# Row statistics and normalisation of an FFN tile spread over slots 2 to 6 of the tile two before

## What was changed

Statistics of the four row groups of the tile two ahead go from slot 6 to slots 2 and 3, two groups in each. Mean, variance, deviation and shift go from slot 6 to slot 4. The four ScalarE activations that write `xn` go from slot 0 of the tile just ahead of the use to slots 5 and 6 of the tile before that slot, two in each. Tile 1 gets its statistics before the first slot.

```diff
-    def statistics(self, dve, x1, x1_in, turn):
+    def statistics(self, dve, x1, x1_in, turn, rows=None):
         dve.wait_ge(x1_in, DMA * turn)
-        for s in range(self.CT):
+        for s in range(self.CT) if rows is None else rows:
             dve.bn_stats(self.stats[:, s, :], x1[:, s, :]).then_inc(self.stat, 1)
...
 # gpsimd, slot(u)
-                t = tile_due(u, 6, 2)
+                t = tile_due(u, 4, 2)
                 if t is not None:
                     norm.deviation(pool, t + 1)
                     shift_rows(t + 1)
...
 # scalar
-            def normalise(t):
+            def normalise(t, half):
                 act.wait_ge(S["shift_ready"], t)
                 wait(act, S["xT_psum"], 2 * t)
-                for s in range(CT):
+                for s in range(half * CT // 2, (half + 1) * CT // 2):
                     last = act.activation(norm.xn[:, s, :], x1_sb[t % XB][:, s, :], ACT.Identity,
                                           bias=shift[:, s:s + 1], scale=norm.rstd[:, s:s + 1])
-                last.then_inc(norm.xn_ready, 1)
+                if half == 1:
+                    last.then_inc(norm.xn_ready, 1)
...
                 second_upper(u + Z2)
-                t = tile_due(u, 0, 1)
-                if t is not None and u >= 0:
-                    normalise(t)
+                for i in range(2):
+                    t = tile_due(u, 5 + i, 2)
+                    if t is not None:
+                        normalise(t, i)
...
 # vector, slot(u)
-                t = tile_due(u, 6, 2)
-                if t is not None:
-                    norm.statistics(dve, x1_sb[t % XB], x1_in[t % XB], t // XB + 1)
+                for i in range(2):
+                    t = tile_due(u, 2 + i, 2)
+                    if t is not None:
+                        norm.statistics(dve, x1_sb[t % XB], x1_in[t % XB], t // XB + 1, range(2 * i, 2 * i + 2))
...
-                t = tile_due(u, 6, 2)
+                t = tile_due(u, 4, 2)
                 if t is not None:
                     norm.mean_var(dve, t + 1, False)
...
             for d, acc in enumerate((turn, z_ps[:, 2, :])):
                 lower_x(acc, 0, d)
+            norm.statistics(dve, x1_sb[1], x1_in[1], 1)
             slot(-Z1)
```

## The program it belongs to

```python
x = x + gnn(_layernorm(x), adj, W, a)           # 16 x 1024 nodes, 256 features
# FFN: 8 experts, each a three-layer net of width 256
def ffn(x):                                     # x is _layernorm of the rows above
    feat = jnp.mean(x, axis=0)
    w = softmax(feat @ Wr + br, axis=-1)
    h = relu(bn1(einsum('bfd,edh->bfeh', x, W1) + b1))
    h = relu(bn2(einsum('bfeh,ehk->bfek', h, W2) + b2))
    y = einsum('bfeh,ehd->bfed', h, Wo) + bo
    return einsum('bfed,fe->bfd', y, w)
x = x + ffn(_layernorm(x))
```

## The kernel as it stood

| | before |
|---|---|
| device time, median of 3 | 2927.73 us (2926.43 to 2928.63) |
| profiled execution: its own time / its span | 2927.11 us / 2925.3 us |
| TensorE busy | 2812.7 us (96%) |
| VectorE busy | 2414.9 us (83%) |
| ScalarE busy | 2141.2 us (73%) |
| GpSimd busy | 703.6 us (24%) |
| granted TensorE clock, mean | 0.993 of full speed |
| chain that ended last: ScalarE `ffn_xn`, line 1131 | 2% |

### Its profile

One profiled execution on the slowest core, in us unless ns is written; L12 is line 12 of the kernel. 1 busy time (PEld: TensorE's weight loads), 2 busy tenths in 40 slices (PEclk: granted clock), 3 DMA queues, 4 the chain that ended last, 5 costly groups with the idle time before them and its releaser, 6 DMA issues.

```text
span 2925.3 us, 48929 instructions
## 1 busy us (share of the span) xinstructions
PE 2812.7 (96%) x17110; PEld 2478.9 (85%) x17110; DVE 2414.9 (83%) x3528; ACT 2141.2 (73%) x3035; POOL 703.6 (24%) x985
## 2 busy tenths in 40 slices
PE   7999999998889999999999999999999999999998
PEld 7989899998678888888888888888888888888887
DVE  7999999996678888888888888888888888888887
ACT  6889888887666676677776676677677777677665
POOL 5888888887100000000000000000000000000000
PEclk9999999999999999999999999999999999999999
DMA  4444444442445455545455445455455445445544
GB/s 145 155 158 152 151 158 151 148 154 93 124 147 156 151 165 159 150 164 160 146 159 160 150 156 160 147 165 160 153 160 160 148 157 161 152 153 161 150 156 136
DMA packets 159980, 445.25 MB, mean 152 GB/s; under 512 B 16016, under 2 KB 73784, under 8 KB 159808
## 3 DMA queue, kind: packets, MB, share of 16 engines
q1 hardware_dynamic: 159808, 442.96, 48.5%
HBM read 401.97 MB, written 40.93 MB: 151 GB/s over the span
## 4 chain that ended last, share of the span: by engine, by line
PE 70%; ACT 3%; DVE 2%; issue 1%; DMA 0%; ACTq 0%; DVEq 0%
PE z_ps L52 16%; PE z_ps L53 16%; PE z_ps L54 16%; PE m_ps L1019 7%; PE m_ps L1021 7%; PE m_ps L1022 7%; ACT ffn_xn L1131 2%; PE turn_ps L994 1%; PE turn_ps L1002 1%; DVE h_lo L1287 1%; DVE h_sums L1294 0%; DVE h_lo L1299 0%; ACT wo_ops L1170 0%; ACT h_hi L1163 0%; PE m_ps L1036 0%
## 5 line engine op out<-in xcount | busy, mean ns | idle before, releaser
L1149 ACT ACTIVATE h<-z_ps,bn_shift,bn_scale 128x512 f32<-128x512 f32 x1024 | 755.7, 775 | 615.0 <-PE z_ps L54 580.3
L1287 DVE TENSOR_TENSOR h_lo<-h_sums,h_hi 128x1792 fp32r<-128x1792 f32 x256 | 518.5, 2026 | 205.6 <-ACT h_hi L1163 202.4
L1019 PE MATMUL m_ps<-h_hi,wo_ops 128*128 128x256 f32 x1792 | 514.5, 287 | 4.0 <-DVE h_lo L1287 4.0
L1022 PE MATMUL m_ps<-h_hi,wo_ops 128*128 128x256 f32 x1792 | 503.9, 281 | 0.0
L1021 PE MATMUL m_ps<-h_lo,wo_ops 128*128 128x256 f32 x1792 | 503.6, 281 | 0.0
L1163 ACT ACTIVATE h_hi<-h_sums 128x1792 fp32r<-128x1792 f32 x256 | 435.4, 1701 | 43.7 <-DVE h_sums L1310 34.0
L86 POOL TENSOR_TENSOR ffn_vareps<-ffn_mv,ln_eps 128x4 f32<-128x4 f32 x32 | 6.4, 199 | 1888.5 <-DVE ffn_mv L80 1888.5
L1294 DVE TENSOR_TENSOR h_sums<-h,gate_row 128x1024 f32<-128x1024 f32 x256 | 313.8, 1226 | 146.9 <-ACT h L1149 127.0
L52 PE MATMUL z_ps<-h_hi,w_hi 128*128 128x512 f32 x1024 | 406.4, 397 | 12.0 <-DVE h_lo L1299 12.0
L52 PE MATMUL z_ps<-xT_hi,w_hi 128*128 128x512 f32 x1024 | 406.6, 397 | 2.3 <-ACT h L1149 1.4
L53 PE MATMUL z_ps<-xT_lo,w_hi 128*128 128x512 f32 x1024 | 405.5, 396 | 0.0
(11 more groups left out here) (149 smaller groups left out, 5485.4 us busy)
## 6 DMA issues: line engine op xcount, KB each, us to landing
wo_ops<-wo_scratch SPq DMA_DIRECT2D x248, 896.0 KB, 6.4
adj_sb<-in_adj SPq DMA_DIRECT2D x128, 512.0 KB, 3.5
gate_row<-w_scratch SPq DMA_DIRECT2D x256, 256.0 KB, 4.6
x_sb<-in_x SPq DMA_DIRECT2D x64, 256.0 KB, 2.8
x_scratch<-x_sb SPq DMA_DIRECT2D x128, 128.0 KB, 1.8
ffn_x<-x_scratch SPq DMA_DIRECT2D x32, 512.0 KB, 7.8
out<-ffn_x SPq DMA_DIRECT2D x31, 512.0 KB, 8.0
wo_scratch<-wo_ops SPq DMA_DIRECT2D x8, 896.0 KB, 4.2
```

The source lines that it names most:

```text
L1019: pe.matmul(m_at(q), w_hi, x_hi[:, x, :], start=e == 0 and q in OPENERS, stop=False, skip_group_check=True)
L1022: done = pe.matmul(m_at(q), w_lo, x_hi[:, x, :], start=False, stop=e == E - 1, skip_group_check=True)
L1149: return act.activation(dst, src, ACT.Relu, bias=bn_shift[layer][:, col], scale=bn_scale[layer][:, col])
L1287: dve.tensor_tensor(h2_lo[s % 2][:, :, :], g2[:, 1:8, :], bits(h2_hi[s % 2][:, :, :]), ALU.subtract) \
```

## Expected

TensorE was taken as the FFN block's limit, waiting once a tile for `xn`. Net 0.85 us a tile, or 26 us, plus 1 us in the first tile: 2927.7 - 27 = 2901 us, range 2891 to 2916.

## Timing with the edit

The edit saved 1.1% of the run time.

| | before | after |
|---|---|---|
| device time, median | 2927.68 us (2926.43 to 2928.63, 4 runs) | 2893.84 us (2892.45 to 2895.14, 4 runs) |
| ratio after / before, 95% interval | | 0.9886 (0.987 to 0.9901) |
| profiled execution: its own time / span | 2927.11 / 2925.3 us | 2895.14 / 2893.3 us |
| TensorE busy | 2812.7 us (96%) | 2811.0 us (97%) |
| ScalarE busy | 2141.2 us (73%) | 2134.3 us (74%) |

The kernel is 33.8 us faster, by the ratio 1.1%. No engine's busy time changed by more than 7 us, so the gain is idle time of TensorE, whose share went from 96 to 97%.

The account below looks back on a forecast made before the run.

Parts of the forecast that it names:

- The wait costs 1.06 us a tile, and goes: FFN block: TensorE's wait for `xn` before the transposes, a 1.06 us gap, goes in 31 tiles, 33 us at most.
- The halves of 1.03 us may come back as new waits, 0.2 us in the typical tile: Slots 6 and 7: two `xn` pieces delay ReLUs about 1.8 us against 1.48 slack; perhaps 0.2 us a tile returns.
- VectorE's statistics are only moved: On VectorE, the statistics (1.4 us) change place only; no work is removed.
- The first tile gains 1 us: First tile: a late load could hold VectorE, but one long wait goes; put at 1 us of gain.

## Afterwards

### Why the prediction was right, and where its terms were off

The main cause is as predicted: TensorE waited in each of 31 tiles for ScalarE's four `xn` activations, which stood in the slot just before the transposes; two slots earlier they are ready in time, and nothing replaces the wait. With the activations alone put back to slot 0 the kernel took 2930.6 us and the wait was there again (30.1 us in 31 waits); so all of the 33.8 us hang on where these activations stand.

- *The wait costs 1.06 us a tile, and goes.* It went. From ScalarE's copy of the products in slot 7 to the same copy one tile later, the mean of 30 tiles, a tile became shorter by 67.45 - 66.29 = 1.16 us, somewhat more than the gap. Part of the rest is that TensorE starts slowly after a wait: from the first transpose to the next product it took 1525.44 - 1525.03 = 0.41 us before and 1514.91 - 1514.56 = 0.35 us after.
- *The halves of 1.03 us may come back as new waits, 0.2 us in the typical tile.* This is the step that failed, in its size: nothing came back. The prediction put the delay of the ReLUs at about 1.8 us, without saying from what, against a slack of 1.48. Measured, the slack went from 1.48 to 0.20 us, a delay of 1.28 us. This holds beyond the one tile: in 15 tiles read in each trace, every second one, the slack was 1.48 or 1.49 us before, and after it 0.19 or 0.20 in 13 of them and 0.05 or 0.06 in two. The halves were absorbed in part because ScalarE had been waiting for TensorE there. One such wait, of 0.24 us, in slot 6 of the trace before:

```profile
1504.77 1.70 ACT L1163 ACTIVATE h_hi<-h_sums 128x1792 fp32r<-128x1792 f32 x1
1506.38 1.43 ACT L1149 ACTIVATE h<-z_ps,bn_shift,bn_scale 128x512 f32<-128x512 f32 x2
1508.05 0.78 ACT L1149 ACTIVATE h<-z_ps,bn_shift,bn_scale 128x512 f32<-128x512 f32 x1 [0.24 <-PE z_ps L54]
...
1510.31 0.40 PE L52 MATMUL z_ps<-xT_hi,w_hi 128*128 128x512 f32 x1
```

The high part started 5.54 us before that matmul and 4.89 us after the change, so the first half added 0.65 us and the second the other 0.63. The mechanism is real, though. ScalarE and VectorE form a loop from slot to slot (high part, ReLUs, gating, low part, sums) that takes 7.81 us from slot 0 to slot 1, where no piece of `xn` stands (1520.79 - 1512.98 in the trace after), and TensorE's slot takes 8.06: the loop wins back about 0.25 us in a slot without a piece of `xn` and starts with some slack. With all four activations in slot 5 the ReLU came 0.2 us too late for its bank and the kernel took 2903.1 us; with all four in slot 5 and again in slot 6 it took 2952.1 us, with 43.9 us of waits for the ReLU. The change fits with 0.20 us to spare.
- *VectorE's statistics are only moved.* Right, within about 2 us. Run a second time in slot 6 they made the time 2.3 us longer (2896.1 us) and the profiled span 0.5 us, and VectorE's wait there for the high part of `h2` shrank from 1.77 to 0.45 us: it took the 1.4 us in.
- *The first tile gains 1 us.* It lost 3.3 us: the copy of the products in its slot 7 starts at 840.9 instead of 837.6 us. Of this 1.35 us were there at the high part of `h2` in slot 2, and 1.9 us arose between there and the copy. ScalarE's high part and the copy before, after, and with the activations alone put back to slot 0:

```profile
788.34 1.70 ACT L1163 ACTIVATE h_hi<-h_sums 128x1792 fp32r<-128x1792 f32 x1
...
837.64 1.02 ACT L1195 ACTIVATE products<-m_ps 128x1024 f32<-128x1024 f32 x1
```

```profile
789.69 1.70 ACT L1164 ACTIVATE h_hi<-h_sums 128x1792 fp32r<-128x1792 f32 x1
...
840.89 1.01 ACT L1196 ACTIVATE products<-m_ps 128x1024 f32<-128x1024 f32 x1
```

```profile
789.85 1.70 ACT L1164 ACTIVATE h_hi<-h_sums 128x1792 fp32r<-128x1792 f32 x1 [0.74 <-DVE h_sums L1313]
...
839.19 1.02 ACT L1196 ACTIVATE products<-m_ps 128x1024 f32<-128x1024 f32 x1
```

That is 49.30, 51.20 and 49.34 us: the moved statistics cost nothing on this stretch, and the two halves for tile 2 cost 1.9 of their 2.06 us. They meet the making of the third layer's weights there; TensorE waits for the low part of `h1`, so the loop of ScalarE and VectorE sets the pace, and each half comes back nearly whole. Of the 1.35 us, 0.6 us are there at the end of the attention block, whose code is the same (VectorE's last instruction on `attn_ps` starts at 710.69 instead of 710.07 us, and between 709.4 and 711.0 us in the other kernels run); where the rest arises stays open.

The sum: 30 x 1.16 = 34.8 us, less 3.3 in the first tile, is 31.5 of the 32.0 us in the spans. The forecast of 2901 us was 7 us too high. It charged 1.06 - 0.85 = 0.21 us of return in each of 31 tiles (6.5 us) that isn't there, and missed 0.1 us a tile (3 us) in the wait; the first tile goes the other way by 4 us, so these misses cancel in part. The medians differ by 1.8 us more than the spans of the two profiled executions do, which makes up the 7 us.

Why the statistics had to move at all is seen in two kernels that left them in slot 6. With half of `xn` in slot 7 and half in slot 0 the time was 2924.7 us: the wait shrank only from 31.0 to 24.9 us, since the first half delays the second by way of the loop. With all of `xn` in slot 7 it was 2922.1 us: the wait for `xn` was gone, but 22.7 us of waits for the ReLU had come. The place accounts for that without the statistics: in the trace before, the ReLUs that this delays end 1.16 us before the matmul that needs their bank (1517.21 and 1518.37 us), and four activations of 2.06 us in all go beyond that by 0.90 us; the kernel was 0.91 us a tile slower than the one after. With the statistics in slot 6, slot 7 is the earliest place where ScalarE needn't wait for the shift: in the trace of the kernel with `xn` in slots 7 and 0, GpSimd finished the shift only at 1510.21 us, after ScalarE had passed slot 6 (1507.72). Moving the statistics by itself gains nothing, but it opens slots 5 and 6, where less goes beyond the slack: with all of `xn` in slot 5 the kernel was only 0.30 us a tile slower than with the two halves. No kernel had the statistics moved and `xn` in slot 7, so that the statistics cost nothing there is read from the traces' times and not shown by a run.

Two statements of the Trainium skill bear on this. The page "PSUM — Partial Sum Buffer", section "Engine vs sequencer instructions", says that the queues of ScalarE, VectorE and GpSimd are strictly first in, first out; the traces agree, the ReLUs stand behind the halves of `xn` in every slot shown. "Perfetto Trace Analysis", section "Identifying the Most-Contended Engine", says that matmul busy share is not a good measure of how close a kernel is to its limit, because pipelined matmuls look smaller in the trace. This case agrees that the share misleads: with all of `xn` in slot 5 the span was 7.6 us longer than after the change (2900.9 against 2893.3 us), and the same 17110 matmuls were shown busy for 2816.6 instead of 2811.0 us, so 5.6 us of the time lost count as busy and the share is 97% in both.

### What to carry to other kernels

When one engine waits once a tile for work of another that runs in order, ask how long before the deadline the last piece of that work ends, and put it as early as its inputs allow; splitting it doesn't help if the first piece delays the second. The price is a lag in the loop of the other engines: compare the loop's own period (here 7.81 us) and TensorE's slot (8.06 us), add the pieces, and check the slack at each matmul that waits for a bank or an operand. Neither an engine's idle share (ScalarE's quarter) nor the instruction count answers that. Where the loop itself sets the pace, as in the first tile here, an added piece costs nearly its whole length (1.9 of 2.06 us).

### What the runs showed of the hardware

After a wait TensorE also starts more slowly: the first 128x512 matmul after one took 0.50 us instead of 0.40 and the next one started 0.34 instead of 0.24 us behind it, with all of `xn` in slot 5; four transposes with a wait ahead took 0.41 instead of 0.35 us to the next product. A wait of 0.2 us a tile read off the starts thus cost 0.30 us a tile in the measured time. Such a wait also hides from the list of TensorE's waits: where all of `xn` stood in slot 5, the listed waits of the matmuls for the ReLU add up to 3.5 us in the whole FFN block (2.8 us after), while the kernel took 9.2 us longer, because the modelled end of a matmul (0.28 us long, with the next one due after 0.12) covers a gap that short. The weight loads show it better: 10.7 us in 31 waits for the ReLU against 3.9 us in 5 after the change.
